# Transformer tower: the second layer norm's centring as two open products, the values among the score units

## The chip, the cores and the metric

The kernel runs on one core of a Trainium2 chip, in one launch. The metric is the device time of that launch in microseconds; smaller is better. Engines: PE is TensorE, DVE is VectorE, ACT is ScalarE, POOL is GpSimd, SP issues most of the DMAs.

## The reference

The input x is (4, 64, 128, 64). It is cut into patches along time, transformed by a real DFT and a linear map to tokens h of shape (4, 1024, 64). Then, cut to what matters here:

```python
h = tok(x, W)                              # (4, 1024, 64)
h = h + mixer(layernorm(h))                # state space mixer; it ends in a batch norm:
#   out = (out - mean) * rsqrt(var + 1e-5) * gamma + beta   mean, var over batch and tokens
h = h + ffn(layernorm(h))                  # attention and a mixture of 8 experts, top 2:
#   a = rmsnorm(x, ln1); q, k, v = a @ wq.T, a @ wk.T, a @ wv.T; rotary q, k; causal softmax
#   x = x + attention @ wo.T; x = x + sum_e weight_e * expert_e(rmsnorm(x, ln2))
```

The change lies between the batch norm and the first attention scores.

## The kernel before

Tokens lie along the free axis and channels along the partitions. Two batches share the 128 partitions, so there are 2 pairs of 1024 tokens. Most work is done in units of 512 tokens: u = 0 to 3 is pair u // 2, half u % 2. H holds the tokens, mix the mixer's output before its batch norm, each (128, 2, 1024). ps is PSUM, 8 banks of 512 fp32 columns. Every engine runs its own list of instructions in the written order, and semaphores tie them together. One fp32 product appears in the trace as two matmul instructions.

**The mixer's end.** TensorE (from L1225) works through mixer_center, mixer_var, mixer_in, mixer_ssm, mixer_y and mixer_out of each unit; all go through the helper `one` (L1255). Idle products of zeros (L1219) stand between them, as many as HOLD_FOR = (3, 6, 8, 10, 0) says; the ten stand between mixer_ssm(1, 1) and mixer_y(1, 1). mixer_sum (DVE, L963) writes mix and its sums, ScalarE squares for the variance (L706), and the bn_mean product (L1338) averages over channels and batches.

**Batch norm.** VectorE and ScalarE make bnscale and bnshift of it (L1006 to L1013, each 128x1), and affine_ready is told. ScalarE applies them to mix in place, an Identity for each unit (L715), and VectorE adds mix to H (L1017).

**Second norm.** TensorE centres H over channels with the matrix `center` (bank u), ScalarE squares the result (L721), TensorE averages the squares with `chan_mean` (bank 4 + u). ScalarE takes two logarithms of each variance (L727, L728) and an exponential (L730); later the exponential of the other (layer_deviation, L735). VectorE makes hr = centred * ln1 * ms (both_norms, L1024) and normed = centred * inv2 (layer_norm, L1029).

**Rotation.** rot_items are six: queries of pair 0 (two halves), keys (two halves), queries of pair 1. For each, TensorE makes the plain and the turned projection, VectorE multiplies them by cosine and sine (rotate, L1042 and L1043), GpSimd adds the two (L533), ScalarE rounds the sum to fp32r (high_part, L740) and VectorE subtracts for the low part (low_part, L1049), which raises rot_split. The loop of VectorE does rotate(i), then low_part(i - 1). The sync engine waits for rot_split and copies queries and keys into their stacked form (L373, L401), each as three or six DMAs in one queue.

**Values.** `values()` (L1355) makes 32 products, 64 instructions, of hr with wv into banks 3 and 4 after the six rotation items; ScalarE copies them into V (place_values, L748).

**Scores.** The order of the attention is written out by hand in ORDER. A slot is a score unit: masks (L1436) and score products (L1442) into one of banks 0 to 2 in turn, a row maximum by VectorE (find_max, L1078), and only then is the bank free again. The first twelve slots are batch 0's first half, the next ones batch 1's. A prob unit makes the transposed scores (L1461) in banks 3 to 6, ScalarE exponentiates (L837), GpSimd masks the diagonal (L557), and a value group multiplies by V (L1477) into bank 7. The first prob unit stands behind slot 23 and waits for v_placed. The first score unit waits for the masks, for all rotations to have read their banks, and for the stacked keys and queries of its batch. Behind the attention come out projection, router and experts (L1517, L1588); of these, the change touches only two waits.

## Time and profile before

| | us |
|---|---|
| median of 3 runs | 415.72 |
| lowest, highest | 413.83, 418.76 |
| the profiled execution's own time | 415.93 |
| its span, first to last instruction | 414.2 |
| PE busy in it | 378.4 |
| DVE busy | 270.2 |
| ACT busy | 216.0 |
| POOL busy | 123.2 |

The mean granted clock of TensorE over the span is 0.929 of full. The profiled execution is one run; its instructions give the durations below. Busy time of TensorE is modelled, since its matmuls are pipelined, and contains drain as well as streaming; a group of matmuls that runs together can overlap itself.

### The profile page before, as it was taken

To read this page: it belongs to the slowest core of one execution; us is meant where nothing else is said; L and a number is where in the kernel's file an instruction comes from. 1 tells how busy PE (TensorE), PEld (TensorE's weight loads), DVE (VectorE), ACT (ScalarE), POOL (GpSimd) and SP (SyncE) were. 2 spreads that over 40 slices of the span, in tenths; PEclk is the share of its full clock that TensorE was granted. 3 is DMA by queue.
4 is the path that set the end of the run, shared out by engine and by line. 5 is a ranking of instruction groups with operands and counts; after the bars stand their busy time and mean duration, and the time that the engine had idled before them with its cause. 6 is when DMAs were issued, how large, how long until landed. Compare 5 with 4: busy or idle time off the path is not lost.

```text
span 414.2 us, 7273 instructions
## 1 busy us (share of the span) xinstructions
PE 378.4 (91%) x2780; PEld 204.5 (49%) x2780; DVE 270.2 (65%) x468; ACT 216.0 (52%) x331; POOL 123.2 (30%) x104
## 2 busy tenths in 40 slices
PE   8989998956778999999989989799988999999996
PEld 8854444512237745455443534254545554664554
DVE  0024677653597879799799774457687776576572
ACT  1027523525922234596778798695666344354350
POOL 1009940000152021211072255311437062072070
PEclk9899999965996559699999999899999999999999
DMA  7980000300036364000000002736308206700101
GB/s 274 426 328 2 2 2 0 102 1 0 0 78 154 101 158 100 14 15 3 17 2 15 1 28 49 174 105 205 116 2 171 58 14 193 226 10 2 25 2 25
DMA packets 15517, 33.09 MB, mean 80 GB/s; under 512 B 7084, under 2 KB 7340, under 8 KB 14972
## 3 DMA queue, kind: packets, MB, share of 16 engines
q1 hardware_dynamic: 11592, 30.47, 24.5%
q10 hardware_dynamic: 3892, 2.17, 1.7%
q8 instruction: 22, 0.36, 0.4%
q14 instruction: 11, 0.09, 0.1%
HBM read 21.35 MB, written 1.18 MB: 54 GB/s over the span
## 4 chain that ended last, share of the span: by engine, by line
PE 69%; DVE 14%; ACT 8%; issue 4%; SPq 2%; DMA 2%; POOL 1%; DVEq 0%; ACTq 0%; POOLq 0%
PE ps L1517 14%; PE ps L1255 11%; PE ps L1442 9%; PE ps L1249 7%; PE ps L1477 6%; PE ps L1461 4%; PE ps L1588 3%; PE ps L1591 3%; DVE small L1078 3%; PE ps L1589 3%; PE ps L1436 3%; ACT early L837 2%; PE ps L1219 2%; SPq L440 1%; PE ps L1225 1%
## 5 line engine op out<-in xcount | busy, mean ns | idle before, releaser
L1078 DVE TENSOR_REDUCE small<-ps 128x1 f32<-128x512 f32 (+3 forms) x160 | 91.8, 630 | 19.0 <-PE ps L1442 18.2
L837 ACT ACTIVATE early<-ps 128x1024 f32<-128x1024 f32 (+3 forms) x96 | 74.4, 809 | 36.9 <-PE ps L1461 35.6
L871 ACT ACTIVATE early<-ps 128x512 f32<-128x512 f32 x96 | 56.5, 599 | 61.3 <-PE ps L1517 54.3
L1517 PE MATMUL ps<-QT,KT 64*128 64x512 f32 x384 | 69.7, 409 | 2.3 <-ACT early L871 2.3
L1442 PE MATMUL ps<-KT,QT 64*128 64x512 f32 (+3 forms) x192 | 64.0, 470 | 0.2
L1255 PE MATMUL ps<-work,params 128*128 128x512 f32 (+2 forms) x104 | 46.4, 642 | 8.9 <-DVE work L952 3.0
L1517 PEld LDWEIGHTS ps<-QT,KT 64*128 64x128 f32 x384 | 37.7, 184 | 27.3 <-issue 17.1
L1461 PE MATMUL ps<-QT,KT 64*128 64x512 f32 (+3 forms) x192 | 49.4, 414 | 1.9 <-ACT early L837 1.6
L557 POOL TENSOR_SCALAR_AFFINE_SELECT early<-early 128x512 f32<-128x512 f32 x32 | 20.5, 641 | 98.5 <-ACT early L837 98.5
L1477 PE MATMUL ps<-early 128*32 128x512 f32 (+3 forms) x384 | 44.0, 539 | 0.3 <-ACT work L808 0.3
L1442 PEld LDWEIGHTS ps<-KT,QT 64*128 64x128 f32 x192 | 34.0, 222 | 13.9 <-DVE small L1078 11.7
L1202 DVE TENSOR_TENSOR work<-early,ps 128x512 f32<-128x512 f32 x48 | 31.4, 683 | 12.5 <-ACT early L871 9.7
L1517 PE MATMUL ps<-QT,kparts 64*128 64x512 f32 x192 | 38.7, 389 | 0.0
L1191 DVE TENSOR_TENSOR work<-ps,early 128x512 f32<-128x512 f32 x32 | 20.6, 685 | 25.9 <-PE ps L1592 25.8
L1461 PEld LDWEIGHTS ps<-QT,KT 64*128 64x128 f32 x192 | 25.3, 203 | 23.0 <-ACT early L837 16.7
L1255 PEld LDWEIGHTS ps<-work,params 128*128 128x128 f32 (+2 forms) x104 | 14.5, 178 | 31.6 <-issue 13.7
L1249 PE MATMUL ps<-early,spec 64*64 64x256 f32 x512 | 29.9, 380 | 0.0
L1436 PE MATMUL ps<-masks 64*128 64x128 bf16 (+2 forms) x192 | 26.3, 241 | 3.3 <-DVE small L1078 1.3
L598 POOL TENSOR_TENSOR work<-work 128x512 f32<-128x512 f32 x8 | 10.4, 1295 | 50.8 <-DVE work L1191 50.2
L1249 PEld LDWEIGHTS ps<-early,spec 64*64 64x64 f32 x512 | 18.6, 133 | 13.8 <-issue 6.9
L533 POOL TENSOR_TENSOR work<-work 128x512 f32<-128x512 f32 x6 | 8.8, 1458 | 51.9 <-DVE work L1043 51.9
L601 POOL TENSOR_TENSOR work<-work 128x512 f32<-128x512 f32 x14 | 18.1, 1294 | 16.1 <-DVE work L1191 14.9
(179 smaller groups left out, 577.5 us busy)
## 6 DMA issues: line engine op xcount, KB each, us to landing
early<-routing_weights SPq DMA_DIRECT2D x64, 128.0 KB, 3.0
early<-in_x SPq DMA_DIRECT2D x2, 2304.0 KB, 16.8
early<-in_x SPq DMA_DIRECT2D x2, 2048.0 KB, 12.5
QT<-high SPq DMA_DIRECT2D x16, 128.0 KB, 2.6
QT<-high SPq DMA_DIRECT2D x8, 256.0 KB, 4.7
QT<-low SPq DMA_DIRECT2D x8, 256.0 KB, 5.0
KT<-kparts SPq DMA_DIRECT2D x12, 128.0 KB, 2.7
work<-in_rope SPq DMA_DIRECT2D x2, 512.0 KB, 4.4
```

The lines of the kernel that those rows point to most:

```text
L837: act.activation(PT[:, G % 4, 2 * a:2 * a + 2, 0:w], ps[:, bank:bank + 2, 0:w], ACT.Exp, scale=float(HD) ** -0.5).then_inc(probs_ready, 1)
L871: act.activation(silu1[:, n % 4, :], ps[:, n % 3, :], ACT.Silu).then_inc(silu_ready, 1)
L1078: dve.tensor_reduce(dst, src, AX.X, ALU.max).then_inc(maxed, 1)
L1191: dve.tensor_tensor(gated_y[u % 2][:, side, :], ps[:, 6 + side, :], gates[:, b % 2, 2 * q + side, :], ALU.mult).then_inc(gy_ready, 1)
L1202: dve.tensor_tensor(hid[n % len(hid)], silu1[:, n % 4, :], ps[:, 3 + n % 3, :], ALU.mult).then_inc(hid_ready, 1)
L1249: mm = pe.matmul(ps[CHAN * q:CHAN * (q + 1), 2 * g + half, 0:256], spec[rows, r, :], moving, start=r == 0, stop=r == PATCH - 1)
L1255: return pe.matmul(ps[rows, bank, :], lhsT, rhs, start=True, stop=True)
L1436: pe.matmul(at[:, :, keys], ident_of[rows, part, :], mask_ts[rows, part, keys].rearrange("p (h s) -> p h s", h=1) .broadcast_to([CHAN, nh, ...
L1442: mm = pe.matmul(ps[:, bank, at:at + ns * P], QT[rows, b, h // 2, P * tb:P * (tb + 1)], KT[rows, b, P * s0:P * (s0 + ns)], start=not diag, ...
L1461: mm = pe.matmul(ps[:, bank + g, 0:t1 - t0], KT[rows_of(g), b, P * j:P * (j + 1)], QT[rows_of(g), b, a, t0:t1], start=True, stop=True)
L1477: mm = pe.matmul(ps[32 * h:32 * h + 32, 7, t0 - HALF * half:HALF], V[:, b, j, h % 2, :], PT[:, G % 4, h, 0:t1 - t0], start=(j == 0), stop= ...
L1517: return pe.matmul(ps[:, bank, :], w[rows, q, i, :], cut(t[b], c)[rows], start=term == 0, stop=term == 2)
```

## The change

The centring of the second norm is split. H + mix * bnscale + bnshift is centred as center(H) + (center scaled by bnscale)(mix) + center(bnshift). The first part (plain_part) is issued while the mixer still runs, into a PSUM bank that stays open. The second (L1368 on, scaled_center, made by VectorE of `center` and bnscale) closes the bank. The third is one column, cshift, which ScalarE takes as the bias of its Square and VectorE as a column operand of both_norms and layer_norm. The factor ln1 moves into the projection weights, which GpSimd scales once at the start. H itself is still needed later: the Identities on mix move behind the last high_part on ScalarE, and the four adds to H move to GpSimd, behind the rotations, and two later waits for h2_ready keep the order.

The idle products of HOLD_FOR become (3, 6, 8, 2, 4, 6). The banks of norm, variance, rotation and values are renamed, and rotation items 4 and 5 wait for the rotations of items 2 and 3. VectorE does low_part(3) ahead of rotate(4). The values leave their place ahead of the scores and are issued in eight portions behind slots 2 to 9. In their old place stand 28 products of the identity with itself (hold_clock). The first prob unit, instead of the first score unit, waits for the last rotation.

Left out here are the declarations of the new semaphores, blank lines and unchanged lines.

```diff
@@ -47,7 +47,8 @@
 HOLD = 8
-HOLD_FOR = (3, 6, 8, 10, 0)
+HOLD_FOR = (3, 6, 8, 2, 4, 6)
+VALUES_AT, HOLD_SCORES = 2, 28
 WARM = 12
@@ -257,7 +258,8 @@
         shift, dist, var = small[:, 13:14], small[:, 14:15], small[:, 15:16]
-        negmean, bnscale, bnshift = small[:, 9:10], small[:, 10:11], small[:, 11:12]
+        negmean, bnscale, bnshift, cshift = small[:, 9:10], small[:, 10:11], small[:, 11:12], small[:, 64:65]
+        scaled_center = spec[:].rearrange("p r o -> p (r o)")[:, 0:P]
         maxima = small[:, 16:48].rearrange("p (c j h) -> p c h j", c=2, j=4)
@@ -308,8 +310,11 @@
-        def rot_bank(i):
-            return (4, 6, 0, 2)[i % 4]
+        norm_banks, var_banks, value_banks = (4, 0, 6, 7), (1, 2, 3, 5), (7, 3)
 ...
+        def rot_banks(i):
 ...
+            return ((1, 2), (3, 5), (4, 0), (6, 7), (3, 4), (5, 6))[i]
         rot_items = [("q", 0, 0), ("q", 0, 1), ("k", 0, 0), ("k", 0, 1), ("q", 1, 0), ("q", 1, 1)]
@@ -523,6 +528,8 @@
             pool.tensor_copy(ident_r[:], par("ident")).then_inc(ident_ready, 1)
+            a, w = cols["wq"][0], cols["wv"][0] + cols["wv"][1] - cols["wq"][0]
+            pool.tensor_tensor(params[:, a:a + w], params[:, a:a + w], par("ln1").broadcast_to([P, w]), ALU.mult).then_inc(weights_scaled, 1)
             pool.wait_ge(patches_ready, BATCH)
@@ -539,6 +546,7 @@
                     h = cut(H[:, p, :], c)
+                    pool.wait_ge(h2_ready, UNITS)
                     pool.tensor_tensor(h, h, cut(mix[:, p, :], c), ALU.add).then_inc(base_ready, 1)
@@ -567,6 +575,10 @@
             pool.memset(rden, 1.0).then_inc(den_blank, 1)
+            for u in range(UNITS):
+                h = cut(H[:, u // 2, :], u % 2)
+                pool.wait_ge(bn_ready, u + 1)
+                pool.tensor_tensor(h, h, cut(mix[:, u // 2, :], u % 2), ALU.add).then_inc(h2_ready, 1)
             for n in range(NSTEP):
@@ -709,23 +721,18 @@
             act.activation(bnscale, bnscale, ACT.Exp, scale=-0.5).then_inc(bnrstd_ready, 1)
-            for u in range(UNITS):
-                m = cut(mix[:, u // 2, :], u % 2)
-                act.wait_ge(affine_ready, 1)
-                act.activation(m, m, ACT.Identity, bias=bnshift, scale=bnscale).then_inc(bn_ready, 1)
 ...
             act.wait_ge(sqs_ready, 3)
+            act.wait_ge(cshift_out, 1)
             for u in range(UNITS):
                 act.wait_ge(centered2, u + 1)
-                act.activation(cut(sq2[u // 2], u % 2), ps[:, u, :], ACT.Square).then_inc(sq2_ready, 1)
+                act.activation(cut(sq2[u // 2], u % 2), ps[:, norm_banks[u], :], ACT.Square, bias=cshift).then_inc(sq2_ready, 1)
             for u in range(UNITS):
 ...
                 act.wait_ge(var2_ready, u + 1)
-                act.activation(m, ps[:, 4 + u, :], ACT.Ln, bias=par("eps56"), scale=1.0 + EPS_RMS).then_inc(logs_ready, 1)
-                act.activation(s, ps[:, 4 + u, :], ACT.Ln, bias=par("eps5")).then_inc(logs_ready, 1)
+                act.activation(m, ps[:, var_banks[u], :], ACT.Ln, bias=par("eps56"), scale=1.0 + EPS_RMS).then_inc(logs_ready, 1)
+                act.activation(s, ps[:, var_banks[u], :], ACT.Ln, bias=par("eps5")).then_inc(logs_ready, 1)
                 act.wait_ge(logs_ready, 2 * u + 1)
@@ -746,7 +753,7 @@
                 act.activation(V[:, b, :, :, 0:32:2].rearrange("p j g d -> p (j g) d"),
-                               ps[:, 3 + b % 2, 2 * P * p:2 * P * (p + 1)].rearrange("p (n d) -> p n d", d=HD),
+                               ps[:, value_banks[b % 2], 2 * P * p:2 * P * (p + 1)].rearrange("p (n d) -> p n d", d=HD),
                                ACT.Copy).then_inc(v_placed, 1)
@@ -756,6 +763,11 @@
                     layer_deviation(3)
+            for u in range(UNITS):
+                m = cut(mix[:, u // 2, :], u % 2)
+                act.wait_ge(centered2, u + 1)
+                act.wait_ge(affine_ready, 1)
+                act.activation(m, m, ACT.Identity, bias=bnshift, scale=bnscale).then_inc(bn_ready, 1)
             for b in range(BATCH):
@@ -1011,23 +1023,23 @@
             dve.scalar_tensor_tensor(bnshift, negmean, bnscale, par("beta"), ALU.mult, ALU.add).then_inc(affine_ready, 1)
-            for u in range(UNITS):
-                m, h = cut(mix[:, u // 2, :], u % 2), cut(H[:, u // 2, :], u % 2)
-                dve.wait_ge(bn_ready, u + 1)
-                dve.tensor_tensor(h, h, m, ALU.add).then_inc(h2_ready, 1)
+            dve.tensor_scalar(scaled_center, par("center"), bnscale, None, ALU.mult).then_inc(scaled_ready, 1)
+            dve.wait_ge(cshift_ready, 1)
+            dve.tensor_copy(cshift, ps[:, 5, 2:3]).then_inc(cshift_out, 1)
             dve.wait_ge(patches_ready, BATCH)
 ...
                 dve.wait_ge(r_ready, u + 1)
-                dve.scalar_tensor_tensor(cut(hr[u // 2], u % 2), ps[:, u, :], par("ln1"), cut(ms[u // 2], u % 2),
-                                         ALU.mult, ALU.mult).then_inc(hr_ready, 1)
+                dve.wait_ge(cshift_out, 1)
+                dve.scalar_tensor_tensor(cut(hr[u // 2], u % 2), ps[:, norm_banks[u], :], cshift, cut(ms[u // 2], u % 2),
+                                         ALU.add, ALU.mult).then_inc(hr_ready, 1)
             def layer_norm(u):
                 dve.wait_ge(s2_ready, u + 1)
-                dve.tensor_tensor(cut(normed[:, u // 2, :], u % 2), ps[:, u, :], cut(inv2[u // 2], u % 2),
-                                  ALU.mult).then_inc(normed_ready, 1)
+                dve.scalar_tensor_tensor(cut(normed[:, u // 2, :], u % 2), ps[:, norm_banks[u], :], cshift, cut(inv2[u // 2], u % 2),
+                                         ALU.add, ALU.mult).then_inc(normed_ready, 1)
             for u in range(3):
@@ -1037,10 +1049,10 @@
                 kind, p, c = rot_items[i]
-                bank = rot_bank(i)
+                plain, turned = rot_banks(i)
                 dve.wait_ge(rot_ready, i + 1)
-                dve.tensor_tensor(cut(prod_cos, i % 2), ps[:, bank, :], cut(cos_t, c), ALU.mult).then_inc(rot_taken, 1)
-                dve.tensor_tensor(cut(prod_sin, i % 2), ps[:, bank + 1, :], cut(sin_t, c), ALU.mult).then_inc(rot_taken, 1)
+                dve.tensor_tensor(cut(prod_cos, i % 2), ps[:, plain, :], cut(cos_t, c), ALU.mult).then_inc(rot_taken, 1)
+                dve.tensor_tensor(cut(prod_sin, i % 2), ps[:, turned, :], cut(sin_t, c), ALU.mult).then_inc(rot_taken, 1)
             def low_part(i):
@@ -1050,11 +1062,13 @@
             for i in range(len(rot_items) + 1):
+                if i == 4:
+                    low_part(i - 1)
                 if i < len(rot_items):
 ...
                     rotate(i)
-                if i:
+                if i and i != 4:
                     low_part(i - 1)
@@ -1104,6 +1118,7 @@
                     dve.wait_ge(wo_ready, 2 * p + c + 1)
+                    dve.wait_ge(h2_ready, UNITS)
                     dve.tensor_tensor(x1, ps[:, bank, :], cut(normed[:, p, :], c), ALU.add).then_inc(x1_ready, 1)
@@ -1213,10 +1228,10 @@
             pe.wait_ge(pads_blank, 3)
-            def idle_products(count):
+            def idle_products(count, bank=4):
                 for _ in range(count):
-                    pe.matmul(ps[:, 4, 0:P], zeros[:, 0:P], zeros[:, 0:P], start=True, stop=True)
+                    pe.matmul(ps[:, bank, 0:P], zeros[:, 0:P], zeros[:, 0:P], start=True, stop=True)
             idle_products(WARM)
@@ -1319,6 +1334,11 @@
             pe.matmul(ps[:, 5, 0:1], par("bn_mean"), tot0, start=True, stop=True).then_inc(bnmean_ready, 1)
+            def plain_part(u):
 ...
+                pe.matmul(ps[:, norm_banks[u], :], par("center"), cut(H[:, u // 2, :], u % 2),
+                          start=True, stop=False).then_inc(plain_ready, 1)
@@ -1327,59 +1347,78 @@
             mixer_ssm(1, 1)
-            idle_products(HOLD_FOR[3])
+            pe.wait_ge(g_ready, 2)
+            plain_part(0)
+            pe.wait_ge(y_ready, 3)
+            plain_part(2)
+            pe.wait_ge(shift_ready, 1)
+            idle_products(HOLD_FOR[3], 5)
             mixer_y(1, 1)
 ...
             mixer_out(1, 1)
-            idle_products(HOLD_FOR[4])
+            pe.wait_ge(g_ready, 3)
+            plain_part(1)
+            pe.wait_ge(y_ready, 4)
+            plain_part(3)
+            idle_products(HOLD_FOR[4], 2)
             pe.wait_ge(tot_ready, 2)
 ...
+            idle_products(HOLD_FOR[5], 2)
 ...
+            pe.wait_ge(affine_ready, 1)
+            pe.matmul(ps[:, 5, 2:3], par("center"), bnshift, start=True, stop=True).then_inc(cshift_ready, 1)
+            pe.wait_ge(scaled_ready, 1)
             for u in range(UNITS):
-                pe.wait_ge(h2_ready, u + 1)
-                one(u, par("center"), cut(H[:, u // 2, :], u % 2)).then_inc(centered2, 1)
+                pe.matmul(ps[:, norm_banks[u], :], scaled_center, cut(mix[:, u // 2, :], u % 2),
+                          start=False, stop=True).then_inc(centered2, 1)
+            pe.wait_ge(o_ready, UNITS)
+            pe.wait_ge(cshift_out, 1)
             for u in range(UNITS):
                 pe.wait_ge(sq2_ready, u + 1)
-                one(4 + u, par("chan_mean"), cut(sq2[u // 2], u % 2)).then_inc(var2_ready, 1)
-            def values():
 ...
-                pe.wait_ge(hr_ready, UNITS)
-                pe.wait_ge(rot_taken, 10)
-                for u in range(UNITS):
-                    for j in range(4):
-                        for half in range(2):
-                            hrows = slice(CHAN * half, CHAN * (half + 1))
-                            t0 = HALF * (u % 2) + P * j
-                            mm = pe.matmul(ps[:, 3 + half, P * u + 32 * j:P * u + 32 * (j + 1)],
-                                           hr[u // 2][hrows, t0:t0 + P], par("wv", hrows), start=True, stop=True)
-                            if (u, j) == (UNITS - 1, 3):
-                                mm.then_inc(v_ready, 1)
+                one(var_banks[u], par("chan_mean"), cut(sq2[u // 2], u % 2)).then_inc(var2_ready, 1)
+            def values(u, part):
 ...
+                for j in (2 * part, 2 * part + 1):
+                    for half in range(2):
+                        hrows = slice(CHAN * half, CHAN * (half + 1))
+                        t0 = HALF * (u % 2) + P * j
+                        mm = pe.matmul(ps[:, value_banks[half], P * u + 32 * j:P * u + 32 * (j + 1)],
+                                       hr[u // 2][hrows, t0:t0 + P], par("wv", hrows), start=True, stop=True)
+                        if (u, j) == (UNITS - 1, 3):
+                            mm.then_inc(v_ready, 1)
 ...
+            def hold_clock(bank, count):
 ...
+                for _ in range(count):
+                    pe.matmul(ps[:, bank, 0:P], par("ident"), par("ident"), start=True, stop=True)
 ...
+            pe.wait_ge(weights_scaled, 1)
             for i, (kind, p, c) in enumerate(rot_items):
-                bank = rot_bank(i)
+                plain, turned = rot_banks(i)
                 if i < 2:
 ...
                 else:
-                    pe.wait_ge(rot_taken, 2 * (i - 4) + 2)
+                    pe.wait_ge(rot_taken, 2 * i - 2)
                 if kind == "q":
                     pe.wait_ge(hr_ready, 2 * p + c + 1)
-                    one(bank, par("wq"), cut(hr[p], c))
-                    one(bank + 1, par("wq_rot"), cut(hr[p], c)).then_inc(rot_ready, 1)
+                    one(plain, par("wq"), cut(hr[p], c))
+                    one(turned, par("wq_rot"), cut(hr[p], c)).then_inc(rot_ready, 1)
                 else:
                     pe.wait_ge(hr_ready, UNITS - 1 + c)
-                    for at, name in ((bank, "wk"), (bank + 1, "wk_rot")):
+                    for at, name in ((plain, "wk"), (turned, "wk_rot")):
                         for pair in range(PAIRS):
 ...
                     mm.then_inc(rot_ready, 1)
-            values()
             pe.wait_ge(masks_in, 16)
-            pe.wait_ge(rot_taken, 2 * len(rot_items))
+            hold_clock(1, HOLD_SCORES)
+            pe.wait_ge(rot_taken, 10)
             ident_of, mask_ts = (masks[:, 2 * i:2 * i + 2, :] for i in range(2))
@@ -1452,7 +1491,8 @@
                 if n == 0:
-                    pe.wait_ge(v_placed, 4)
+                    pe.wait_ge(v_placed, BATCH)
+                    pe.wait_ge(rot_taken, 2 * len(rot_items))
                 if a == 0 and j == 0:
@@ -1568,6 +1608,8 @@
                     max_slot(n)
+                    if VALUES_AT <= n < VALUES_AT + 2 * UNITS:
+                        values(*divmod(n - VALUES_AT, 2))
                 elif kind == "prob":
```

## Rows read from the trace of the kernel before

**Rows 1.** The page: part 1 (TensorE), part 5 (GpSimd's adds: busy, mean ns).
```profile
PE 378.4 (91%) x2780; PEld 204.5 (49%) x2780; DVE 270.2 (65%) x468; ACT 216.0 (52%) x331; POOL 123.2 (30%) x104
...
L533 POOL TENSOR_TENSOR work<-work 128x512 f32<-128x512 f32 x6 | 8.8, 1458 | 51.9 <-DVE work L1043 51.9
```

**Rows 2.** Chain of waits, 85 to 128 us: start us, us, what.
```profile
85.26 5.65 PE ps L1255 x6
...
92.88 0.57 PE ps L1338 x2
...
94.87 0.23 DVE small L1013
...
104.17 0.69 ACT work L727
...
122.74 0.61 DVE kparts L1049
123.37 0.47 SPq L401
...
125.19 2.64 DMA KT<-kparts
...
128.08 0.51 PE ps L1436 x4
```

**Rows 3.** Windows: length, busy (x) of PE, PEld, DVE, ACT, POOL; granted clock, DMA.
```profile
85.00:90.00 5.00, 4.74 (x6) 1.53 (x6) 2.35 (x5) 0.00 (x0) 0.00 (x0) 0.54 0.01 2
...
100.00:105.00 5.00, 5.00 (x10) 2.13 (x9) 0.00 (x0) 2.62 (x5) 0.00 (x0) 0.75 0.00 0
...
125.00:130.00 5.00, 3.69 (x48) 3.42 (x47) 2.94 (x5) 1.99 (x6) 1.97 (x2) 0.64 0.72 178
...
165.00:170.00 5.00, 4.83 (x24) 2.25 (x24) 3.84 (x7) 2.20 (x6) 0.90 (x2) 0.74 0.09 31
...
87.12:90.90 3.78, 3.78 (x5) 1.17 (x4) 1.45 (x3) 0.81 (x2) 0.00 (x0) 0.50 0.00 0
98.38:102.51 4.13, 4.13 (x6) 1.69 (x5) 0.40 (x1) 1.46 (x3) 0.00 (x0) 0.50 0.00 0
129.02:135.70 6.68, 6.68 (x40) 5.12 (x38) 6.53 (x12) 0.00 (x0) 0.00 (x0) 0.50 0.47 125
...
129.02:153.98 24.96, 24.67 (x125) 15.62 (x123) 21.75 (x41) 6.09 (x9) 1.91 (x3) 0.51 0.51 127
154.43:166.86 12.43, 11.64 (x92) 5.95 (x89) 11.95 (x24) 6.60 (x10) 2.31 (x4) 1.00 0.41 105
```

**Rows 4.** Timeline: start us, us, engine, line, operation, count, idle before.
```profile
79.75 2.50 PE L1219 MATMUL ps<-work 128*128 128x128 f32 x20
...
95.13 2.93 ACT L715 ACTIVATE mix<-mix,small 128x512 f32<-128x512 f32 x4 [0.48 <-DVE small L1013]
...
98.58 0.34 PEld L1255 LDWEIGHTS ps<-H,params 128*128 128x128 f32 x1 [0.52 <-issue]
...
99.44 0.34 PEld L1255 LDWEIGHTS ps<-H,params 128*128 128x128 f32 x1 [0.52 <-issue]
...
103.11 3.60 PE L1255 MATMUL ps<-work,params 128*128 128x512 f32 x8
...
109.34 0.75 DVE L1024 SCALAR_TENSOR_TENSOR work<-ps,params,work 128x512 f32<-128x512 f32 x1 [0.92 <-ACT work L730]
...
111.86 1.27 DVE L1029 TENSOR_TENSOR early<-ps,work 128x512 f32<-128x512 f32 x2
...
116.19 5.57 PE L1255 MATMUL ps<-work,params 128*64 128x512 f32 x16 [1.06 <-DVE early L1029]
...
120.91 0.63 ACT L740 ACTIVATE kparts<-work 128x512 fp32r<-128x512 f32 x1 [1.19 <-POOL work L533]
...
122.89 3.88 PE L1355 MATMUL ps<-params,work 64*128 64x32 f32 x64 [1.14 <-DVE work L1043]
...
134.56 0.50 PE L1436 MATMUL ps<-masks 64*128 64x256 bf16 x2
```

2 lines of the change are left out of this document (1 added, 1 removed).

## The prediction

> **What bounds the kernel now.** I read the page's busy shares first: TensorE is busy 91% of the span [rows 1]. The share alone says little, so I went to the chain of waits for the stretch that the diff touches [rows 2], then to the windows for the clock and for who is full in each stage [rows 3], and last to the timeline for durations [rows 4]. The reader is to see four things.
>
> (a) TensorE stands still from 82.25 (end of the idle products, 79.75 + 2.50) to 85.26, and the granted clock falls to the lower of its two levels, 1.2 for 2.4 GHz, about there (0.54 over 85 to 90). It stays low through the batch norm's tail and the second norm's centring, and comes back at about 102.5 (0.75 over 100 to 105) [rows 3]. An fp32 instruction of 512 columns is issued every 0.86 us at the low level (98.58 to 99.44) and every 0.43 at the high one (eight in 3.60, with the last one's drain) [rows 4]. A product is two of these: 1.71 and 0.86 us.
> (b) From the affine's end (94.87 + 0.22) to the first logarithm of the second norm (104.17) pass 9.08 us: an Identity on ScalarE, an add on VectorE, four centrings at the low clock, one mean [rows 2].
> (c) The chain then runs over ScalarE and VectorE down to the low part of the keys (123.35), SP's issues (123.37 to 125.19) and a landing of 2.64 us; the scores start at 128.08 [rows 2]. The 64 value matmuls (122.89, 3.88 us [rows 4]) lie inside that wait and cost nothing.
> (d) The clock has fallen again at 126 (0.64 over 125 to 130) and stays low until about 154. Yet over the first twelve score units VectorE is busy 6.53 of 6.68 us, so there the low clock costs almost nothing; over 129.02 to 153.98 it is busy 21.75 of 24.96, against 11.95 of 12.43 in the stretch behind, at the high clock [rows 3].
>
> **Part 1: batch norm tail.** Behind out_w, TensorE now has plain_part(1), plain_part(3) and 4 idle products ahead of the bn_mean product. It leaves out_w at about 90.7. All at the low clock: 3.4 us for the two products, 8 idle instructions at twice 0.125 (2.50 us for 20 [rows 4]) is 2.0, end at 96.1. All at the high clock: 1.7 + 1.0, end at 93.4. In this trace the clock rose some 4.1 us into an unbroken run of 128x128 products (98.38 to 102.5 [rows 3]); the new run starts at 87.12, so I let it rise near 92: the first product at the low level, the rest high, end at 94.2. bn_mean was issued at 92.88, hence +1.3. The small operations from there to the affine took 2.2 us and take 2.05 at the higher clock: affine done at 96.3 (from 95.3 to 98.2). plain_part(0), plain_part(2) and 2 idle products in front of mixer_y(1,1) take 1.7 + 0.5 us where ten idle products took 2.5: nothing changes, the pause before 85.26 stays, and the fall with it.
>
> **Part 2: centring.** After the affine: scaled_center on VectorE, not shown in the trace, between 0.2 (the one-column operation at 94.87 [rows 2]) and 0.75 (a 512-column one at 109.34); I take 0.2, as 128 columns are nearer to the first. The one-column shift product runs beside it. Weight load and handover 0.35; four products of 0.86 = 3.4; the first mean 0.86 and 0.2 to ScalarE. Sum 5.0, first logarithm at 101.3 instead of 104.17: -2.9. If the clock stays low: 0.55 + 6.85 + 1.7 + 0.2 = 9.3 from 98.2, thus 107.5: +3.3. The squares (0.6 each) hide behind products of 0.86. The plain halves are priced in part 1. The Identities move to the end of ScalarE's list (2.93 us for four [rows 4]) and end about 128, ahead of place_values, which waits far longer for its values. The four adds go to GpSimd, at 1458 ns each [rows 1] some 5.8 us, behind its last rotation sum and ahead of the first mask, which is due only after the first probabilities; with that cover gone they would cost up to 5.8. The weights times ln1 run on GpSimd while it is idle.
>
> **Part 3: rotations.** The four layer_norm operations take a column operand too: from 0.64 (two in 1.27) toward 0.75 [rows 4], I take +0.07 each, +0.3 on the chain. low_part(3) now stands ahead of rotate(4). Before, the low part began at 122.74, right behind rotate(4), and ended at 123.35 [rows 2]. The high part that it needs is done at 120.91 + 0.63 = 121.54 [rows 4], so it can end at 122.2: -1.1 for the keys, which every SP issue behind inherits. Keys land at 127.83 - 2.9 + 0.3 - 1.1 = 124.1. Items 4 and 5 wait for later rotations (the rotation of item 2, of item 3), both taken by the time TensorE gets there.
>
> **Part 4: 28 idle products.** They follow rotation item 5, whose products end at 121.7 before (116.19 + 5.57 [rows 4]) and, 2.6 earlier, at 119.1 after. 56 instructions at 0.125 are 7.0 us: end at 126.1. That is 2.0 us behind the keys, so the scores start at 126.1, 2.0 earlier than before, and TensorE's queue, not the transfer, releases them.
>
> **Part 5: values among the scores.** Eight portions behind slots 2 to 9, in all the same 3.88 us, now on TensorE between score units. The first twelve units took 6.48 us of TensorE at the low clock (128.08 to 134.56 [rows 2, 4]), so at most 3.2 at the high one. Together 7.1: the twelve are through at 133.2, with instruction gaps 133.5, against 134.56; with the reduce behind, VectorE is about 1.3 earlier than before. If all of it runs at the low clock it is 14.2 us: 140.3, 5.7 later. What stood in the shadow of a transfer is now on the path, and it eats 0.7 of the 2.0 won.
>
> The page "TensorE: Matmul & The Clock Gate" of the Trainium skill, section "LDWEIGHTS", puts a weight load at columns over 1.2 GHz, 107 ns for 128 columns; the row has 64 matmuls with their loads in 3.88 us, 61 ns each [rows 4], and the row decides. By the page's figure, an estimate, the values would be 6.8 us and my sum 2.9 us higher.
>
> **Part 6: the clock in the score stage.** If it stayed high from 129 to 154, VectorE's 15.2 us of work behind the first twelve units (21.75 - 6.53) would take 15.9 at the share of the later stretch (0.96) instead of 18.3 (24.96 - 6.68): -2.4. But it fell once inside a stretch of just such units, with TensorE nearly full (0.74 over 165 to 170 [rows 3]). I take it as high past the values and low again before 154, and count half: -1.2, bounds 0 and -2.4.
>
> **Sum.** Against the profiled execution, 415.93 us (span 414.2 and 1.7 around it; the median of the runs is 415.72): -1.3 - 1.2 = -2.5, thus 413.4. Nothing behind 154 is changed by the diff; what is won or lost there is carried to the end.
>
> **Rivals.**
> A. The clock falls while the values are still going out. For it: it fell at 126.4 (the 0.64 over 125 to 130) in a stretch of values alone, with TensorE busy, and near 167 among score units. Against it: for 12 us from 154.43 it held, with gaps on TensorE (11.64 of 12.43). Half of the 7.1 us doubles: +3.5 on -1.3, nothing from part 6: 418.1. This is the case on the other side; it decides once more than about 1.3 us of that work is done at the low level.
> B. The clock holds until 154 and the fall near 167 goes too: -1.3 - 2.4 and up to 0.7 more: 411.5.
> C. The clock does not rise in the plain products: first logarithm 3.3 later, where the forecast has it 2.9 earlier, so the scores start 6.2 later than there; with parts 5 and 6 as in the forecast 413.4 + 6.2 = 419.6. Against it: the run of products is longer than the one that raised the clock before.
> D. Value matmuls with other units' weight loads between them lose their overlap and cost what an idle product costs, 0.125 each: 8.0 us for 64, the twelve units through at 137.3, +2.8, with -1.2: 417.5. By the Trainium skill's figure above it would be 416.3. For it: each load has 128 columns as an idle product's. Against it: the 61 ns are measured, in alternating row halves, and the order of the matmuls inside a portion is unchanged.
> E. The centring is hidden anyway, or the clock does not fall at 85 in the timed runs: then both kernels run it at the high level, the gain of part 2 shrinks to some 0.7, and the time is about 415.5. The pause of 3.0 us is there in both kernels, so this is a matter of the run.
>
> **How the numbers follow.** Forecast 0.43, A 0.2, B 0.13, C 0.07, D 0.07, E 0.1. The predicted time is the likeliest case's, 413.4 (its own range 411.5 to 415.5). The range 409.5 to 419.0 reaches from below B to between A and C and leaves out about 2 in 10. A measurement of this kernel can tell about 1% (4.2 us) from no change. Faster by more: half of B and a tenth of the forecast and E, with what I may have missed, 0.19. Slower by more: C, and the tails of A and D, 0.12. Within: 0.69.
>
> **What would show it.** Right: bn_mean about 1.3 later; the first logarithm 5 us behind the affine; keys' low part ahead of rotate(4); the first mask product right behind the last idle product, with the keys landed 2.0 earlier; 0.5 us of values behind each of eight units; clock 1.00 until at least 133. Wrong: a clock at 0.50 while values go out (A), centrings 1.7 us apart (C), value matmuls 0.12 apart at the high clock (D), the first prob unit waiting for place_values, or the scores released by the keys' transfer.

## The result and the profile after

| | before | changed |
|---|---|---|
| median of 4 runs each, us | 414.77 | 410.41 |
| lowest, highest | 413.77, 418.76 | 410.02, 412.73 |
| profiled execution | 415.93 (span 414.2) | 410.55 (span 408.8) |

Ratio 0.9889, 95% interval 0.9845 to 0.9933. A second set, 12 runs of the changed kernel on another occasion, gave 412.66 and 0.9919 (0.9884 to 0.9955). So the change makes the kernel faster by about 1%. The forecast was 413.4 with a range of 409.5 to 419.0, and 411.5 to 415.5 for the likeliest case. The first set lies inside the wide range and below the likeliest case's own; the second lies inside both.

The changed kernel's timeline of the tail and the second norm (start, length, engine, line, operation, count). L1339 is a plain half, L1234 idle products, L1367 the mean's product, L1026 scaled_center, L1374 the scaled halves, L734 the first logarithm, L1041 layer_norm, L1061 the low parts, L1395 the 28 idle products, L406 the keys' issues, L1475 a score mask:

```profile
78.26 1.98 PE L1339 MATMUL ps<-H,params 128*128 128x512 f32 x4
...
83.77 5.78 PE L1270 MATMUL ps<-work,params 32*128 32x512 f32 x6 [3.08 <-DVE work L964]
...
89.34 2.43 PE L1339 MATMUL ps<-H,params 128*128 128x512 f32 x4
...
91.61 1.05 PE L1234 MATMUL ps<-work 128*128 128x128 f32 x8
...
92.50 0.28 PE L1367 MATMUL ps<-small,params 128*128 128x2 f32 x2
...
94.22 0.22 DVE L1025 SCALAR_TENSOR_TENSOR small<-small,params 128x1 f32<-128x1 f32 x1
94.36 0.28 DVE L1026 TENSOR_SCALAR spec<-params,small 128x128 f32<-128x128 f32 x1
...
94.74 3.68 PE L1374 MATMUL ps<-mix,spec 128*128 128x512 f32 x8
...
99.32 0.69 ACT L734 ACTIVATE work<-ps,params 128x512 f32<-128x512 f32 x1 [0.17 <-PE ps L1270]
...
104.48 0.75 DVE L1036 SCALAR_TENSOR_TENSOR work<-ps,small,work 128x512 f32<-128x512 f32 x1 [0.92 <-ACT work L737]
...
107.00 1.40 DVE L1041 SCALAR_TENSOR_TENSOR early<-ps,small,work 128x512 f32<-128x512 f32 x2
...
115.14 2.52 DVE L1061 TENSOR_TENSOR kparts<-work,kparts 128x512 fp32r<-128x512 f32 x2 [0.22 <-ACT kparts L747]
...
116.98 6.42 PE L1395 MATMUL ps<-params 128*128 128x128 f32 x56
...
117.77 1.89 SPq L406 DMA_DIRECT2D KT<-kparts  x3
...
123.32 0.35 PE L1475 MATMUL ps<-masks 64*128 64x256 bf16 x4
```

The first score units, in the same view (L1092 is the maximum, L1387 the value products, L755 place_values):

```profile
123.93 6.58 DVE L1092 TENSOR_REDUCE small<-ps 128x2 f32<-128x256 f32 x12 [1.10 <-PE ps L1481]
...
126.17 0.19 PEld L1387 LDWEIGHTS ps<-params,work 64*128 64x128 f32 x1
...
126.28 0.64 PEld L1387 LDWEIGHTS ps<-params,work 64*128 64x128 f32 x9
...
128.77 1.23 ACT L755 ACTIVATE early<-ps 128x256 f32<-128x256 f32 x4 [3.85 <-PE ps L1387]
...
129.36 0.11 PEld L1475 LDWEIGHTS ps<-masks 64*128 64x128 bf16 x2 [0.33 <-DVE small L1092]
```

Windows of the changed kernel (length, then busy time and count of PE, PEld, DVE, ACT, POOL, then granted clock, DMA share, GB/s):

```profile
85.00:90.00 5.00, 5.00 (x6) 1.85 (x6) 1.87 (x4) 0.81 (x2) 0.00 (x0) 0.50 0.00 0
90.00:95.00 5.00, 4.73 (x29) 3.63 (x28) 1.86 (x12) 1.31 (x4) 0.00 (x0) 0.96 0.00 0
...
125.00:130.00 5.00, 4.94 (x84) 4.48 (x82) 4.86 (x10) 1.23 (x4) 3.76 (x4) 1.00 0.32 81
130.00:135.00 5.00, 4.28 (x30) 3.23 (x31) 4.04 (x10) 0.59 (x1) 0.00 (x0) 0.64 0.11 21
```

```profile
123.32:129.36 6.04, 6.03 (x105) 5.69 (x104) 5.29 (x11) 2.19 (x6) 5.44 (x5) 1.00 0.48 121
131.40:148.47 17.07, 16.85 (x80) 9.87 (x79) 14.22 (x27) 6.09 (x9) 1.91 (x3) 0.50 0.54 135
```

How to read them against before. The mean's product goes at 92.50; the affine ends at 94.44 (94.22 + 0.22). From there the first logarithm is 4.88 away, where it was 9.08 [rows 2]: eight instructions in 3.68 us are issued at the high level. The clock was low over 85 to 90 and is at 0.96 over 90 to 95. The second of the keys' two low parts ends at 117.66, and the keys' three issues follow at once. The idle products run to 123.3 and the first mask starts as they end, so TensorE's queue releases the scores. The value loads stand between the score units' own; where nine follow each other they take 0.64 us together, while a single one lasts 0.19, so they overlap. VectorE takes the first twelve maxima in 6.58 us (123.93 to 130.51), with hardly a gap, and place_values starts at 128.77.

The difference of the two profiled executions, mark by mark (us; each is the distance between two starts or ends in the timelines):

| stretch | before | changed | difference |
|---|---|---|---|
| start to mixer_y(1, 1) | 85.26 | 83.77 | -1.49 |
| to the mean's product | 7.62 | 8.73 | +1.11 |
| to the affine's end | 2.21 | 1.94 | -0.27 |
| to the first logarithm | 9.09 | 4.87 | -4.21 |
| to the first mask | 23.91 | 24.01 | +0.10 |
| to the twelfth maximum | 7.61 | 7.18 | -0.43 |
| to the end | 278.52 | 278.33 | -0.19 |

The sum is -5.38. The first line is no part of the change: it is the clock in the kernel's first 16 us, as the last section shows. Without it the change is worth 3.9 us in these two executions, and 3.4 of them lie between mixer_y(1, 1) and the first logarithm.

### The profile page after: what moved, and what is told of

Its sections match the earlier page's. It is cut to its first block and busy times, and to the rows that moved or that the text cites. A ratio compares the mean times of both kernels' runs of the same rounds, so it can differ in the third digit from the quotient of the medians.

```text
span 408.8 us, 7426 instructions
## 1 busy us (share of the span) xinstructions
PE 379.3 (93%) x2850; PEld 207.1 (51%) x2850; DVE 267.6 (65%) x466; ACT 216.1 (53%) x331; POOL 128.5 (31%) x109
## 5 line engine op out<-in xcount | busy, mean ns | idle before, releaser
L1092 DVE TENSOR_REDUCE small<-ps 128x1 f32<-128x512 f32 (+3 forms) x160 | 91.7, 631 | 18.4 <-PE ps L1481 17.6
L1481 PE MATMUL ps<-KT,QT 64*128 64x512 f32 (+3 forms) x192 | 62.0, 449 | 0.2
L1481 PEld LDWEIGHTS ps<-KT,QT 64*128 64x128 f32 x192 | 31.8, 207 | 13.7 <-DVE small L1092 12.1
L1475 PE MATMUL ps<-masks 64*128 64x128 bf16 (+2 forms) x192 | 24.9, 229 | 2.1 <-DVE small L1092 1.3
L1264 PEld LDWEIGHTS ps<-early,spec 64*64 64x64 f32 x512 | 18.6, 133 | 13.8 <-issue 6.9
```

What stands on the lines that cost most here:

```text
L1092: dve.tensor_reduce(dst, src, AX.X, ALU.max).then_inc(maxed, 1)
L1264: mm = pe.matmul(ps[CHAN * q:CHAN * (q + 1), 2 * g + half, 0:256], spec[rows, r, :], moving, start=r == 0, stop=r == PATCH - 1)
L1475: pe.matmul(at[:, :, keys], ident_of[rows, part, :], mask_ts[rows, part, keys].rearrange("p (h s) -> p h s", h=1) .broadcast_to([CHAN, nh, ...
L1481: mm = pe.matmul(ps[:, bank, at:at + ns * P], QT[rows, b, h // 2, P * tb:P * (tb + 1)], KT[rows, b, P * s0:P * (s0 + ns)], start=not diag, ...
```

## The experiments

My theories were: the tail and the centring pay nearly all (theory 1); the high clock in the score stage pays (theory 2); the 28 idle products are mostly a delay (theory 3). All ratios are to the kernel before, timed in turn with it on the same chip.

| kernel | median us | ratio (interval) | mixer_y(1, 1) to first log | first log to first mask | mask to 12th maximum |
|---|---|---|---|---|---|
| before | - | 1 | 18.92 | 23.91 | 7.61 |
| changed, again | 412.66 | 0.9919 (0.9884 to 0.9955) | 13.95 | 24.01 | 7.18 |
| oldvalues | 415.17 | 0.9957 (0.9920 to 0.9994) | 15.65 | 24.27 | 7.65 |
| nohold | 416.77 | 1.0035 (0.9998 to 1.0072) | 15.35 | 22.38 | 12.07 |
| scoresonly | 414.49 | 0.9961 (0.9922 to 1.0000) | 18.92 | 23.76 | 7.18 |
| loworder | 412.35 | 0.9902 (0.9864 to 0.9941) | 15.53 | 24.01 | 7.18 |
| hold20 | 411.23 | 0.9876 (0.9813 to 0.9938) | 13.95 | 22.27 | 7.70 |
| hold20b | 409.89 | 0.9849 (0.9798 to 0.9900) | 15.62 | 22.28 | 7.68 |
| hold20low | 413.65 | 0.9975 (0.9935 to 1.0015) | 15.61 | 23.25 | 10.26 |
| clockonly | 414.94 | 0.9988 (0.9954 to 1.0021) | 16.65 | 23.83 | 7.65 |
| lateplain | 414.82 | 0.9988 (0.9937 to 1.0038) | 17.72 | 24.01 | 7.18 |
| valuesinwait | 413.10 | 0.9928 (0.9888 to 0.9968) | 15.64 | 22.89 | 7.63 |
| doublevalues | 421.98 | 1.0168 (1.0107 to 1.0230) | 15.64 | 24.01 | 14.25 |

The last three columns come from each kernel's profiled execution. Times of whole executions scatter by 1% and more for reasons in the last section, so the columns decide where they and the medians both speak.

**The changed kernel again (after2).** No edit.

> The changed kernel once more, unedited, on the same chip as the next three, as their yardstick. All theories: ratio to the kernel before 0.987 to 0.993.

The ratio is as expected. The tail took 13.95 us, 1.6 less than in the first profile, all ahead of the mean's product (7.13 against 8.73). The clock came back sooner: low from 86.3 to 89.7 here, from 83.6 to 90.4 there. Part 1's bounds of 93.4 and 96.1 put the mean's product 8.1 and 10.8 us behind mixer_y(1, 1). The first profile's 8.73 lies inside, near the lower one; 7.13 lies below it, because the clock came back while out_w was still running.

**Values back ahead of the scores (oldvalues).**

```diff
-            hold_clock(1, HOLD_SCORES)
+            pe.wait_ge(hr_ready, UNITS)
+            pe.wait_ge(rot_taken, 10)
+            for i in range(2 * UNITS):
+                values(*divmod(i, 2))
...
-                    if VALUES_AT <= n < VALUES_AT + 2 * UNITS:
-                        values(*divmod(n - VALUES_AT, 2))
```

> The changed kernel with the values back in one piece ahead of the scores and without the 28 idle products; the split centring and the earlier low part of the keys stay. Theory 1 (the tail and the centring pay for nearly all, the score stage for less than 0.7 us): 410 to 411.5, with the scores released by the keys' transfer some 0.9 us earlier than in the changed kernel and the clock low from about there for some 27 us. Theory 2 (a high clock in the score stage is what pays): 413 or more. Theory 3 (the 28 idle products are mostly a delay): under 410.

415.17, so my 410 to 411.5 missed, and theory 2's 413 looked right. The timeline shows another cause (keys' issues, value matmuls, the twelve maxima):

```profile
121.57 1.75 SPq L406 DMA_DIRECT2D KT<-kparts  x3
...
122.88 4.86 PE L1387 MATMUL ps<-params,work 64*128 64x32 f32 x64 [1.85 <-DVE work L1055]
...
128.46 6.68 DVE L1092 TENSOR_REDUCE small<-ps 128x2 f32<-128x256 f32 x12 [1.76 <-PE ps L1484]
```

The values wait for rotate(4). That now stands behind the low part of the keys, so they start 1 us later behind the first logarithm than before. The clock falls among them, and they take 4.86 us where they took 3.88 [rows 4]. They end at 127.7 and hold up the first scores, which the keys no longer do. Between first logarithm and twelfth maximum this kernel is 0.7 us worse than the changed one (31.92 for 31.19). The times differ by more: loworder, whose marks are those of the changed kernel and which was timed in turn with this one, has 412.35, so 2.8 us less. The other 2 us are not accounted for. Its profiled execution (417.92) is one of its longest, and only its distances between marks are used.

**No idle products (nohold).** hold_clock is left out, the values stay among the score units.

> The changed kernel without the 28 idle products, values still among the score units. TensorE then stands idle some 5 us ahead of the scores and the clock is down when the values go out. Theory 1: the values no longer fit under VectorE's maxima: the first twelve units take 9 to 12 us in place of 6.6, and the time is 413 to 416. Rival (values overlap with the score products at either clock, the idle products only delay): 409.5 to 410.5, the twelve units 6.6 to 7 us.

Keys' issues, first mask and maxima in its timeline, and the window from the first mask to the twelfth maximum:

```profile
117.49 1.75 SPq L406 DMA_DIRECT2D KT<-kparts  x3
...
121.52 0.51 PE L1474 MATMUL ps<-masks 64*128 64x256 bf16 x4 [4.56 <-DMA KT<-kparts]
...
122.54 1.49 DVE L1092 TENSOR_REDUCE small<-ps 128x2 f32<-128x256 f32 x3
...
124.62 0.69 DVE L1092 TENSOR_REDUCE small<-ps 128x2 f32<-128x512 f32 x1 [0.60 <-PE ps L1480]
...
126.81 0.56 DVE L1092 TENSOR_REDUCE small<-ps 128x1 f32<-128x384 f32 x1 [0.74 <-PE ps L1480]
```

```profile
121.52:133.58 12.06, 12.05 (x112) 11.64 (x112) 7.89 (x14) 4.54 (x9) 5.88 (x5) 0.50 0.32 85
```

The first mask comes 1.6 us earlier behind the first logarithm, and the keys' transfer ends the wait of 4.56 us ahead of it. But the clock is at 0.50 throughout, and TensorE is full (12.05 of 12.06) while VectorE waits up to 0.74 us for each product. The twelve units take 12.07 in place of 7.18, 4.9 more, and the whole kernel is no faster than before (1.0035, 0.9998 to 1.0072). The rival, that values overlap at either clock, falls. At the low clock and without values the twelve take 7.6 (before, oldvalues, valuesinwait), so the values cost 4.4 of them. Both the 12.07 and the 416.77 are a little above theory 1's bounds. This is the prediction's rival A with its price: 14.2 us of TensorE was my bound for all at the low clock, and 12.1 is what it took.

**The score part alone (scoresonly).** On the kernel before:

```diff
+                if i == 4:
+                    low_part(i - 1)
...
-                if i:
+                if i and i != 4:
                     low_part(i - 1)
...
-            values()
...
-            pe.wait_ge(rot_taken, 2 * len(rot_items))
+            pe.wait_ge(rot_taken, 8)
+            hold_clock(1, HOLD_SCORES)
+            pe.wait_ge(rot_taken, 10)
...
+                    pe.wait_ge(rot_taken, 2 * len(rot_items))
...
+                    if VALUES_AT <= n < VALUES_AT + 2 * UNITS:
+                        values(*divmod(n - VALUES_AT, 2))
```

> The kernel before with only the later parts of the change: values among the score units, 28 idle products, the low part of the keys ahead of the fourth rotation. Nothing in the norm is touched. Theory 1: the idle products end about when the keys' transfer did (128.1), so the scores start no earlier, and the score stage gives back 0.3 to 0.8: ratio to the kernel before 0.997 to 1.000. Theory 2 (the clock in the score stage pays): 0.993 or less.

0.9961 lies between the two. The marks speak for theory 1: 23.76 and 7.18, so 0.58 us in all up to the twelfth maximum. The stretch from there to the forty-first shows what the clock does in the score stage. Windows of it, and VectorE's waits for TensorE in it, before, changed and scoresonly:

```profile
135.69:156.65 20.96, 20.39 (x103) 12.14 (x103) 17.45 (x35) 7.50 (x11) 2.55 (x4) 0.57 0.58 143
130.50:151.41 20.91, 19.90 (x102) 11.82 (x102) 17.45 (x35) 7.50 (x11) 2.55 (x4) 0.59 0.58 145
135.15:155.78 20.63, 19.68 (x102) 10.93 (x102) 17.44 (x34) 7.48 (x11) 2.54 (x4) 0.67 0.60 145
```

```profile
137.82 5.78 DVE L1078 TENSOR_REDUCE small<-ps 128x2 f32<-128x512 f32 x10 [0.83 <-PE ps L1442]
145.54 5.47 DVE L1078 TENSOR_REDUCE small<-ps 128x1 f32<-128x512 f32 x9 [0.30 <-PE ps L1442]
...
154.43 2.55 DVE L1078 TENSOR_REDUCE small<-ps 128x1 f32<-128x512 f32 x5 [0.45 <-PE ps L1442]
```

```profile
136.84 5.78 DVE L1081 TENSOR_REDUCE small<-ps 128x2 f32<-128x512 f32 x10 [0.39 <-PE ps L1448]
...
153.56 3.90 DVE L1081 TENSOR_REDUCE small<-ps 128x1 f32<-128x512 f32 x7 [0.87 <-PE ps L1448]
```

In scoresonly the clock was low from 136.7 to 143.5 and from 147.0 to 153.8, so for 13.7 of 20.63 us, against 18.0 of 20.96 before. Two waits that fell in its high stretches, the first of them nearly whole, shrank: 0.83 to 0.39, and 0.30 to nothing. One that fell in the high stretch before, but in a low one here, grew from 0.45 to 0.87. Together that makes 0.32 of the 0.33 us by which the stretch is shorter. The longest wait, 1.68 us ahead of the thirty-sixth maximum, fell in a low stretch in every profile, so no run shows what a clock high throughout would give. As a price of this change theory 2 falls: it wanted 2.9 us (a ratio of 0.993), and both parts together give 0.9.

**The order of the low part (loworder).** The two lines of the loop of VectorE undone.

> The changed kernel with the low part of the keys behind the fourth rotation again. Theory 1: the keys land 1.1 later, about when the 28 idle products end, and the time rises by 0 to 0.5 only. Rival (the keys' transfer is what releases the scores in the changed kernel too): plus 1.1 us.

The low part ends 1.07 us later behind the logarithm (19.41 for 18.34), and the first mask is where it was (24.01). With 28 idle products the earlier low part is worth nothing.

**20 idle products (hold20, hold20b).**

```diff
-VALUES_AT, HOLD_SCORES = 2, 28
+VALUES_AT, HOLD_SCORES = 2, 20
```

> The changed kernel with 20 idle products ahead of the scores in place of 28. Without any, the keys released the scores 1.6 us earlier behind the first logarithm than the 28 do; 8 products of 0.227 us are 1.8. Theory 1 (TensorE's queue releases the scores, the clock stays high as long as it is busy up to them): scores 1.6 us earlier, the first twelve units still 7.2 us from the first mask to the last maximum, 1.6 us under the changed kernel. Rival (28 are needed for the clock to last past the values): the twelve units take 8 us or more, and the time is not below the changed kernel's.

> The kernel with 20 idle products once more, as the yardstick of the next three and to narrow its interval. From its first profile: first mask 22.3 us behind the first logarithm, twelfth maximum 7.7 behind that, together 1.2 us under the changed kernel. Ratio to the kernel before 0.985 to 0.991.

Idle products, keys' issues, the last two low parts and the maxima of hold20b:

```profile
118.40 4.63 PE L1395 MATMUL ps<-params 128*128 128x128 f32 x40
...
119.10 1.74 SPq L406 DMA_DIRECT2D KT<-kparts  x3
...
122.32 1.93 DVE L1061 TENSOR_TENSOR low<-work,high 128x512 fp32r<-128x512 f32 x2 [0.85 <-ACT high L747]
...
124.16 6.54 DVE L1092 TENSOR_REDUCE small<-ps 128x2 f32<-128x256 f32 x12
```

The idle products end at 123.0, and the first mask is 1.73 us earlier than with 28. But from the mask to the twelfth maximum it takes 0.5 longer, because VectorE has the low parts of the last two rotations ahead of its maxima: they end 23.5 us behind the first logarithm (122.32 + 1.93 with the logarithm at 100.74), and the first maximum starts just there, 23.4 behind it, where it starts 24.6 behind it with 28. So the twelfth maximum comes 1.2 us earlier, in both executions, and not 1.6. The clock lasts past the values (the rival's 8 us and more did not come). The two sets of runs gave 0.9876 and 0.9849, against 0.9889 and 0.9919 for the changed kernel; the intervals overlap. It has the best medians of this study, but 1.2 us is what the traces show of it.

**20 idle products with the old order (hold20low).**

> 20 idle products, and the low part of the keys behind the fourth rotation again. With 28 the order of the two was worth nothing, since the idle products ended last. Theory 1 (with 20 the keys' transfer ends last): the twelfth maximum comes 0.9 to 1.1 us later behind the first logarithm than in the kernel with 20. Rival: still nothing.

```profile
118.00:123.90 5.90, 4.98 (x42) 4.55 (x40) 5.18 (x8) 2.02 (x4) 2.92 (x2) 1.00 0.65 156
123.95:134.21 10.26, 10.25 (x112) 9.93 (x112) 6.97 (x13) 3.66 (x8) 5.86 (x5) 0.60 0.40 102
```

The keys come 0.98 us later, as expected: now the order counts. But the twelfth maximum comes 3.6 later, not 1. TensorE stood idle for most of a microsecond ahead of the scores, and the clock fell at 126.0, when only part of the values were out (mean 0.60 over the stretch). So 20 is near the edge.

**The clock without the split (clockonly).** On the kernel before, idle products where the changed kernel has plain halves and idle products:

```diff
-HOLD_FOR = (3, 6, 8, 10, 0)
+HOLD_FOR = (3, 6, 8, 10, 11, 6)
...
             pe.matmul(ps[:, 5, 0:2], par("bn_mean"), both, start=True, stop=True).then_inc(bnmean_ready, 1)
+            idle_products(HOLD_FOR[5])
```

> The kernel before, its norm unsplit, with 11 more idle products behind out_w and 6 behind the mean's product, so that TensorE is as busy there as in the changed kernel. Theory A (the clock is most of the tail's 3.4 us): clock up at about 91 to 94, first logarithm 2 to 2.5 us earlier behind mixer_y(1, 1) than before, ratio 0.993 to 0.996. Theory B (the split structure is most of it): at most 1 us earlier, ratio above 0.997.

```profile
90.00:95.00 5.00, 5.00 (x11) 2.60 (x11) 2.27 (x6) 0.87 (x3) 0.00 (x0) 0.51 0.00 0
95.00:105.00 10.00, 8.16 (x43) 5.54 (x42) 3.95 (x12) 6.48 (x13) 0.00 (x0) 1.00 0.01 2
```

The clock is up at 94.9, and the stretch to the first logarithm falls from 18.92 to 16.65: 2.3 us from the clock alone. The split gives the other 1.1 (16.65 to 15.55): affine to logarithm 4.87 in place of 6.22, for 0.25 more ahead of the mean. Theory A holds by the trace, which is one execution. The timed ratio does not bear it out: 0.9988 is where theory B had it, and the interval (0.9954 to 1.0021) contains only A's weak end; 2.3 us would be 0.9945. Part of the difference may lie in the score stage, where the clock stayed low until 156.3 and the stretch from the twelfth to the forty-first maximum took 21.4 us instead of 21.0. This execution's clock was also low from 9.5 to 16.4 and from 74.4 to 77.8, ahead of anything that the edit touches; that lengthens it, but is not the edit's doing.

**The plain halves late (lateplain).**

```diff
-            plain_part(0)
-            plain_part(2)
...
-            plain_part(1)
-            plain_part(3)
...
             for u in range(UNITS):
+                plain_part(u)
                 pe.matmul(ps[:, norm_banks[u], :], scaled_center, cut(mix[:, u // 2, :], u % 2),
```

> The changed kernel with the four plain halves issued behind the affine, each ahead of its scaled half, instead of early. Theory: four more products stand on the path, 2.6 to 3.4 us more from the affine to the first logarithm at the high clock; the mean's product comes 1 to 1.5 us earlier, for nothing stands ahead of it but idle products; but TensorE is less busy behind out_w, so the clock may rise later and the centring take 1.71 us a product: then 6 to 9 us more. Rival (the early halves are only a filler for the clock): under 1 us more in sum from mixer_y(1, 1) to the first logarithm.

```profile
94.65 0.22 DVE L1025 SCALAR_TENSOR_TENSOR small<-small,params 128x1 f32<-128x1 f32 x1
...
95.16 1.10 PE L1339 MATMUL ps<-H,params 128*128 128x512 f32 x2
...
96.11 1.02 PE L1371 MATMUL ps<-mix,spec 128*128 128x512 f32 x2
...
96.96 1.02 PE L1339 MATMUL ps<-H,params 128*128 128x512 f32 x2
...
97.82 1.02 PE L1371 MATMUL ps<-mix,spec 128*128 128x512 f32 x2
```

Plain (L1339) and scaled (L1371) halves alternate, about 0.86 us each at the high clock. Affine to logarithm is 8.31 against 4.87: four more products of 0.86 are 3.44. Ahead of the mean 1.3 us are won back, in sum 2.2 lost. The early halves are no mere filler.

**Each value product twice (doublevalues).** The value products of each portion are issued twice, 64 more matmuls in all.

> The changed kernel with every value product issued twice, so 64 more value matmuls among the first score units. Theory 1 (the values just fit: TensorE was busy through the first twelve units with them, VectorE too): 2.5 to 4 us more between the first mask and the twelfth maximum. Rival (there is room under the maxima): under 0.7 us more.

```profile
123.34:128.60 5.26, 5.26 (x98) 5.25 (x97) 3.26 (x7) 1.59 (x3) 5.26 (x5) 1.00 0.55 135
128.60:137.59 8.99, 8.98 (x85) 8.66 (x83) 3.69 (x6) 1.35 (x4) 0.15 (x1) 0.50 0.01 2
```

7.1 us more, not 2.5 to 4. TensorE is full from the first mask on (5.26 of 5.26), as theory 1 has it, and the stage overruns the clock, which falls at 128.6. There is no room for more under the maxima.

**Values inside the wait (valuesinwait).** The split norm, nothing among the score units; the fourth rotation item in banks 1 and 2, so that the values start right behind the last rotation product:

```diff
-            return ((1, 2), (3, 5), (4, 0), (6, 7), (3, 4), (5, 6))[i]
+            return ((1, 2), (3, 5), (4, 0), (6, 7), (1, 2), (5, 6))[i]
...
-            hold_clock(1, HOLD_SCORES)
+            pe.wait_ge(hr_ready, UNITS)
+            pe.wait_ge(rot_taken, 8)
+            for i in range(2 * UNITS):
+                values(*divmod(i, 2))
+            hold_clock(4, 4)
...
-                    if VALUES_AT <= n < VALUES_AT + 2 * UNITS:
-                        values(*divmod(n - VALUES_AT, 2))
```

> The changed split norm with the values ahead of the scores, but in banks that are free a rotation earlier, so that they start right behind the last rotation product, and 4 idle products behind them. Nothing among the score units. Theory 1 (idle products and values among the units buy time only because the keys' wait has to be filled with something and the values must not end it): values from 17.7 to 21.5 behind the first logarithm, first mask at 22.4, the clock low from there, twelfth maximum 7.6 to 7.7 later: as the kernel with 20 idle products within 0.3 us. Rival (the high clock in the first score units matters): 1 us or more later.

The values ran from 118.65 to 122.42 with the first logarithm at 100.91, the scores after that at the low clock (low from 123.0 to 150.3). Logarithm to twelfth maximum is 30.52: 0.55 more than with 20 idle products, 0.67 less than in the changed kernel. That is outside my 0.3 and below the rival's 1. The first mask came 0.61 later than with 20 idle products, and from there to the twelfth maximum it took no longer (7.63 against 7.68). It shows that the high clock in the first score units isn't needed once the values are out of their way. The timed ratios of this kernel and hold20b differ by 0.8%, more than 0.55 us; what else is in that stays open.

## Why the prediction was right or wrong

- **Part 1** (+1.3 ahead of the mean, affine shorter): +1.11 and -0.27. Right in this execution, and the clock did rise inside the plain products; in after2 it rose earlier, and the mean's product came 0.5 us less behind mixer_y(1, 1) than before, not 1.1 more. Rival C didn't come.
- **Part 2** (first logarithm 5.0 behind the affine, -2.9 in all): 4.88, and -3.37 from mixer_y(1, 1) on. Right in mechanism; scaled_center cost 0.28, above my 0.2. By the traces of clockonly and lateplain it is made of 2.3 us of clock and 1.1 of structure. That is one execution each, and the timed runs of clockonly don't show the 2.3.
- **Part 3** (+0.3 from layer_norm, keys 1.1 earlier): two layer_norms take 1.40 for 1.27, so +0.13 a pair, and the low part ends 0.83 earlier behind the logarithm. Right.
- **Part 4** (56 instructions at 0.125, 7.0 us, TensorE's queue last): the mechanism is right, as loworder and nohold show. The size is not: 6.42 with the drain, 0.113 apart. I had divided the 2.50 us of 20 instructions by their number, drain and all. The first mask came 24.01 behind the logarithm where I had 24.8. That VectorE's own last low parts, which end 23.5 behind the logarithm, would be the next limit isn't in the prediction.
- **Part 5** (7.1 us of TensorE for units and values, so 0.7 of the gain eaten): wrong. Mask to twelfth maximum took 7.18, 0.43 less than before. The term that failed is "so at most 3.2 at the high one": I halved the 6.48 us of a stretch in which VectorE set the pace, and then used the bound as the value. TensorE did units and values in 6.04 us; with the 3.88 for the values, that leaves 2.2 for the units and not 3.2, an estimate. The Trainium skill's page "TensorE: Matmul & The Clock Gate", section "Part 3: Packing small matmuls — row/col tiling", says that weight loads overlap running matmuls only where their row groups differ. The values alternate between the two halves of the rows and so do the heads of the scores. The trace agrees as far as it goes: nine value loads in a row take 0.64 us where one alone lasts 0.19. No run here has them in one row half.
- **Part 6** (-1.2 for a clock that is up in half of the stretch to 154): wrong, it gave nothing (20.91 us between the twelfth and the forty-first maximum, 20.96 before). The step that failed is "high past the values and low again before 154", counted as half: the clock fell at 131.4, 0.9 us behind the twelfth maximum. In this stretch it was then low for 17.1 us, against 18.0 before, so the high clock that the change gained lay over the idle products and the first twelve units, and hardly over VectorE's waits. That these waits depend on TensorE's clock was not wrong: in scoresonly two of them shrink by 0.74 us together at the high clock. Whether all 2.4 us are there stays open.
- **The sum.** -2.5 forecast, -3.9 measured in the profiles without the start. The difference is 0.5 in parts 1 and 2, 0.8 ahead of the mask (parts 3 and 4) and 1.1 behind it (part 5), less 1.0 that part 6 promised and that did not come. Parts 5 and 6 missed by about 1 us each, one way and the other, and nearly cancel; that is luck. The other 1.5 of the profiles' 5.4 us are the start's clock. I had given faster by over 1% a chance of 0.19; the ratio is about there.
- **The rivals.** A's mechanism is real: in nohold, where all the values go out at the low clock, it costs 4.9 us. In the changed kernel the idle products prevent it. The idle products are what the moved values need; they are no gain of their own. B did not come: the clock fell again at 131.4. D didn't come: the loads overlapped among the score units too. Of E, the fall at 83 to 88 was there in all profiled executions.

## What to carry to other kernels

- Work that is moved off a transfer's shadow onto a stage with a full engine must be paid for at the clock of that stage: with the 64 value matmuls the first twelve score units took 7.18 us at the high clock and 12.07 at the low one, and 7.6 at the low one without them.
- A filler that keeps TensorE's clock up should end when the thing it waits for arrives. Look also for what stands next in line: here 28 products ended 1.6 us later than the keys would have let the scores go, but only 1.2 of it could be won, because VectorE was not free sooner.
- To say that a faster clock brought nothing to a stretch, check that the clock was in fact higher there. Here it was 0.59 against 0.57.
- A stretch in which another engine sets the pace says nothing of what TensorE needs. Count the products before halving its time for a faster clock.

## What the runs showed of the hardware that was not expected

The clock in the first 16 us differs between executions of the same instructions, and with it the start of all that follows. The 16 idle instructions behind the first weights, in the timelines of before and of the changed kernel:

```profile
10.78 3.43 PE L1219 MATMUL ps<-work 128*128 128x128 f32 x16
```

```profile
10.71 2.00 PE L1234 MATMUL ps<-work 128*128 128x128 f32 x16
```

Before, the clock was low from 10.4 to 13.8; in the changed kernel's first profile it was high there. mixer_y(1, 1) then starts at 83.7 to 83.9 (changed, nohold, loworder, doublevalues: no low stretch at the start), at 85.1 to 85.6 (before, scoresonly, after2, hold20b, hold20low, lateplain, valuesinwait: a short one) or at 87.0 to 88.3 (hold20, oldvalues, clockonly: a longer one, as from 9.2 to 16.0; clockonly had another from 74.4 to 77.8). Up to there these kernels are alike but for one small GpSimd operation and the filling just ahead of mixer_y(1, 1), which waits for VectorE in all of them. Two executions of one kernel differ in the same way: 83.8 and 85.6 for the changed kernel, 87.0 and 85.1 with 20 idle products.

Later stretches differ too: from the forty-first to the last maximum it took 90.8 us where the clock was high for all or nearly all of it, 92.2 where it was low around 210, and 93.0 to 93.4 where it was low somewhere from 162 to 176. From there to the end it took 164.3 to 165.2 where it was low once for 3.4 us near 265, and 166.7 to 167.4 where it was low for twice as long. The clock is not all of it: clockonly was not low between 156.3 and 412.3 and took 165.6 there. The timed runs agree with the traces: of the kernel before, the fastest run (410.70) had a mean clock of 0.945 over its span, and one of 422.30 had 0.914. The four runs of before in the table differ by 5 us. A change of 1 us needs marks and not medians.
